# A router that searches by wider digits, and masks ahead of states, in a vision tower on one core

## The chip, the cores and the metric

The kernel runs on one core of one Trainium2 chip. The core has a matrix engine (TensorE, PE in the profile), three engines for elementwise work (VectorE or DVE, ScalarE or ACT, GpSimd or POOL), a queue engine that issues DMAs (SyncE or SP), an on-chip memory of 128 partitions, and PSUM, into which TensorE writes. Every engine works through its own instructions in order; they wait for each other by semaphores. The metric is the device time of one execution in microseconds (us).

## The reference

The input is `x`, eight images of 64 channels by 64 by 64. What is computed, cut to what matters here:

```python
h = L0_tok(x)                      # dynamic 3x3 involution, 64*64 = 4096 tokens per image, 64 wide
h = concat([cls_tok, h])           # one class token in front
h = h + retention(layernorm(h))    # Q, K rotated; (Q K^T * decay) V, causal
h = h + ffn(layernorm(h))

def ffn(x):                        # mixture of depths: half of the tokens are worked on
    weights = x @ wr + br          # one router weight per token
    k = int(0.5 * s)
    _, idx = top_k(weights, k)
    sel_idx = idx[:, :k - 1]
    sel = take(x, sel_idx)
    y = gelu(sel @ w1 + b1) @ w2 + b2
    y = y * weights[sel_idx]
    return zeros_like(x).at[sel_idx].set(y) + x
```

The reshape of the involution's output takes the 64 channels by 64 rows as the 4096 tokens and the 64 columns as the features. So each image has 4097 tokens, and the router must find the 2047 tokens of greatest weight, ties broken by position.

## The kernel before

**Tiling and stages.** Images go in pairs, four pairs in all (`NPAIR`). A pair passes three stages. The *involution* cuts the image into 13 strips of five rows (`NG`). The *retention* walks 16 slots of two chunks of 128 tokens (`NSLOT`, `CH`), for both images of the pair. The *FFN* walks 16 steps of two chunks (`NQ`) and computes every token; the router only sets the factor (`wsel`) by which each token's result is multiplied, zero for those not selected. `walk` interleaves: the retention of pair i, then the involution of pair i+1 beside the router's beginning for pair i, then the FFN of pair i beside the router's rest. The last pair has no involution beside it: its router and its FFN stand alone. Each engine has its own loops, written out in this order by hand; `at(j, n, m)` is the semaphore value that stands for the m-th event of pair j.

**Retention, per slot k.** On TensorE: `project(k)`, `score(k-2)`, `from_state(k-3)`, `turn(k-1)`, `keys_values(k-1)`, `output(k-3)`. On VectorE: `rotate(k)` (three instructions, L918 to L920), `states(k-1)` (two, L951, which wait for `keys_values(k-1)`), `mask_scores(k-2)` (L957, waits for `score(k-2)`), `add_residual(k-3)` (L965, waits for `output(k-3)`). In slots 6, 10 and 14 a layer norm's `ln_sum` (L749, L751) follows, in slots 9 and 13 an `ln_var` (L756, L758). ScalarE reads V after `rotate(k)` (`read_v`, L643) and the turned Q and K (L667). `project(k+1)` waits for `rotate(k)` and `read_v(k)`, since they read the one PSUM region that it writes. GpSimd's `add_terms(k)` (L490, L491) follows `rotate(k)`, and `turn(k)` waits for it.

**The router.** A weight is turned into an integer key whose order is the weight's; its upper 16 bits become `hi`, its lower 16 `lo` (both as floats, plus one). The greatest `hi` that at least `TOPK` tokens reach is found digit by digit from the top, then the same for `lo` among the tokens whose `hi` is equal. A digit has two bits, so there are `NDIG` = 8 digits for `hi` (steps 0 to 7) and 8 for `lo` (steps 8 to 15). In each step VectorE

- takes the last step's counts (`take_digit`: L1059 compares counts with `TOPK`, L1061 adds up to the new `best`),
- makes three thresholds for each of the two images (`next_thresholds`, L1043),
- compares 33 keys of each partition with each threshold (`ask_digit`: L1051, 2 x 3 x 33 = 198 elements) and adds each row up (L1054, into `part`),

and TensorE's `count(j, n)` (L1178) sums `part` over the partitions by two matmuls with a matrix of ones. At step 8 `low_halves` (L1036 to L1039) makes `lo` first. Step 16 counts the keys above the found one, step 17 marks the ties, `router_select` ranks them and makes `wsel`. In all `NREQ` = 18 counts.

**Where the counts stand.** Steps 0 to 4 go at strips 8 to 12 of the next pair's involution (`FIRST_ASKING`), behind that strip's `mask_taps`, step 5 right after it (`NEARLY`). TensorE's `count(0)` to `count(3)` stand in its strip loop. In the FFN, `ffn` on VectorE runs steps 6 to 17 in order, with the next pair's `ln_sum` after steps 7 to 10, `centre` after step 10 and `ln_var` after steps 10 to 13. On TensorE one count stands in every FFN step behind the first matmuls (`hidden`, L1391), from `count(4)` at step 0; from step 9 (`TWICE`) a second one in the middle of the output matmuls (L1424). In the last pair counts go two to an FFN step from step 4 (`LATE`). A count that isn't ready holds up all that stands behind it on TensorE. After `router_select` come the `result` pieces (L996, L1001), which need `wsel` and the FFN's output (`yraw`, read by ScalarE, L700), and the stores.

**What limits the FFN's other end.** The next pair's tokens come by DMA (`X`), pass `ln_sum`, `centre`, `square`, `ln_var` and GpSimd's `root` and `normalise`, and are turned by `fill` (L1190) from FFN step 8 on.

## Time and profile before

| what | us |
|---|---|
| median of three runs | 712.97 (710.53 to 713.09) |
| the profiled execution | 713.59 |
| span of its trace | 711.7 |

| engine | busy us of the span | share |
|---|---|---|
| PE (matmul) | 594.5 | 84% |
| DVE | 507.9 | 71% |
| POOL | 359.7 | 51% |
| ACT | 342.8 | 48% |

The chain of work that ended last runs over PE for 42% of the span, over DVE for 20%, over POOL for 16%; 15% is put down to nothing that the profile shows. In a line of the timeline the first number is the start in us from the span's start, the second the time of the group in us; in square brackets is how long the engine stood idle before it and what released it. A line number is that of the kernel before.

### The profile page before, as it was taken

How to read it: one execution, taken by the hardware profiler on the slowest of the kernel's cores; microseconds unless marked ns; L12 is line 12 of the kernel's file. 1: busy time of each engine (PE TensorE's matmuls, PEld its weight loads, DVE VectorE, ACT ScalarE, POOL GpSimd, SP SyncE). 2: the span in 40 equal slices, each digit the busy share in tenths (PEclk: the TensorE clock that was granted, in tenths of full speed). 3: DMA queues.
4: the chain of work that ended last, by engine and by line, in shares of the span. 5: the costliest groups of instructions: out<-in, count | busy, mean ns of one | idle time of the engine just before them, and what ended most of it. 6: DMA issues, size and time to landing. Idle time of an engine off the chain costs nothing.

```text
span 711.7 us, 21875 instructions
## 1 busy us (share of the span) xinstructions
PE 594.5 (84%) x8824; PEld 457.2 (64%) x8824; DVE 507.9 (71%) x1249; ACT 342.8 (48%) x652; POOL 359.7 (51%) x255
## 2 busy tenths in 40 slices
PE   3893489899988899899889899999888899866785
PEld 1482367757766677757767677757766677754564
DVE  1146768966787778966786768966787768957677
ACT  3742324466557533476556533476556522233343
POOL 0002735799139154899039044899039044879100
PEclk9996599999999999999999989999999989988899
DMA  5325101001151411001141411001150410000005
GB/s 181 126 86 145 59 2 61 2 2 60 61 121 61 91 32 62 2 2 66 64 112 61 91 32 61 3 2 67 59 116 2 90 32 2 2 2 1 1 2 120
DMA packets 77672, 38.13 MB, mean 54 GB/s; under 512 B 69382, under 2 KB 76166, under 8 KB 76294
## 3 DMA queue, kind: packets, MB, share of 16 engines
q1 hardware_dynamic: 77314, 36.02, 18.1%
q8 instruction: 72, 1.18, 0.7%
q10 hardware_dynamic: 260, 0.72, 0.3%
q14 instruction: 26, 0.21, 0.1%
HBM read 19.95 MB, written 16.78 MB: 52 GB/s over the span
## 4 chain that ended last, share of the span: by engine, by line
PE 42%; DVE 20%; POOL 16%; issue 15%; DMA 4%; ACT 2%; POOLq 1%; SPq 0%; DVEq 0%
POOL st L463 8%; PE ps L1223 6%; PE ps L1243 4%; PE pa L1170 4%; PE pa L1258 4%; POOL xn L467 4%; DVE st L749 4%; PE ps L1269 4%; PE pt L1279 3%; PE ps L1304 2%; PE ps L1213 2%; PE ps L1290 2%; PE ps L1312 2%; DVE st L756 2%; PE ps L1391 2%
## 5 line engine op out<-in xcount | busy, mean ns | idle before, releaser
L490 POOL TENSOR_TENSOR qk<-terms 128x256 f32<-128x256 f32 x64 | 47.9, 748 | 140.1 <-DVE terms L920 138.6
L463 POOL TENSOR_TENSOR st<-st,half 128x16 f32<-128x16 f32 x32 | 94.9, 2969 | 20.1 <-DVE st L758 19.8
L643 ACT ACTIVATE V<-pa 128x256 f32<-128x256 f32 x64 | 24.6, 384 | 151.5 <-DVE terms L920 151.5
L686 ACT ACTIVATE terms<-ps,b1t 128x512 f32<-128x512 f32 x128 | 80.6, 684 | 31.5 <-PE ps L1391 31.5
L458 POOL TENSOR_TENSOR xn<-X,st 128x1024 f32<-128x1024 f32 x23 | 43.8, 1903 | 79.4 <-DVE st L751 79.3
L1258 PE MATMUL pa<-wproj,xT 64*128 64x192 f32 x512 | 63.3, 367 | 24.4 <-ACT V L643 22.8
L786 DVE TENSOR_TENSOR taps<-ps,cst 126x320 f32<-126x320 f32 (+1 forms) x104 | 45.6, 480 | 51.1 <-PE ps L1223 50.8
L1424 PEld LDWEIGHTS pa<-w2t,terms 128*64 128x64 f32 x2048 | 75.7, 143 | 9.6 <-issue 1.3
L1424 PE MATMUL pa<-w2t,terms 128*64 128x64 f32 x2048 | 76.7, 228 | 0.0
L1391 PE MATMUL ps<-xT,w1t 64*128 64x256 f32 x512 | 76.0, 418 | 0.0
L1258 PEld LDWEIGHTS pa<-wproj,xT 64*128 64x128 f32 x512 | 43.9, 198 | 31.1 <-issue 26.8
L918 DVE TENSOR_TENSOR terms<-pa,cos_t 128x512 f32<-128x512 f32 x64 | 44.1, 689 | 23.7 <-PE pa L1258 22.5
L467 POOL TENSOR_TENSOR xn<-xn,st 128x1024 f32<-128x1024 f32 x27 | 52.1, 1929 | 1.5
L1391 PEld LDWEIGHTS ps<-xT,w1t 64*128 64x128 f32 x512 | 46.3, 195 | 8.1 <-ACT xT L653 0.3
L700 ACT ACTIVATE yraw<-pa 128x256 f32<-128x256 f32 x64 | 24.6, 384 | 52.6 <-PE pa L1424 43.7
L957 DVE TENSOR_TENSOR scores<-ps,cst 128x512 f32<-128x512 f32 x64 | 43.8, 684 | 8.4 <-PE ps L1269 8.4
L1415 PE MATMUL pa<-b2t,cst 128*64 128x256 f32 x256 | 42.8, 413 | 8.2 <-ACT terms L686 8.2
L491 POOL TENSOR_TENSOR qk<-terms 128x256 f32<-128x256 f32 x64 | 48.0, 750 | 0.0
L951 DVE SCALAR_TENSOR_TENSOR P<-P,ps 128x64 f32<-128x64 f32 x128 | 28.0, 219 | 27.2 <-PE ps L1290 24.7
L598 ACT ACTIVATE y<-pa,bn 128x160 f32<-128x160 f32 (+1 forms) x96 | 43.2, 570 | 8.8 <-PE pa L1170 8.5
L1269 PE MATMUL ps<-QKT 64*128 64x128 f32 x512 | 46.0, 296 | 0.9 <-DVE scores L957 0.8
L1279 PE MATMUL pt<-cst,qk 128*128 128x128 f32 x256 | 43.6, 295 | 3.2 <-POOL qk L491 3.2
(165 smaller groups left out, 1277.2 us busy)
## 6 DMA issues: line engine op xcount, KB each, us to landing
X<-h_scratch SPq DMA_DIRECT2D x32, 256.0 KB, 3.9
out_dram<-yraw SPq DMA_DIRECT2D x32, 256.0 KB
h_scratch<-strip SPq DMA_DIRECT2D x48, 160.0 KB, 1.8
sq<-in_x_dram SPq DMA_DIRECT2D x7, 1024.0 KB, 5.0
yraw<-in_x_dram SPq DMA_DIRECT2D x1, 1024.0 KB, 7.5
cos_t<-in_position_tables_dram SPq DMA_DIRECT2D x1, 1024.0 KB, 7.3
sin_t<-in_position_tables_dram SPq DMA_DIRECT2D x1, 1024.0 KB, 9.4
cst<-in_small_constants_dram ACTq DMA_DIRECT2D x1, 695.0 KB
```

Source lines behind the costliest of these rows:

```text
L463: nc.gpsimd.tensor_tensor(st[:, q, 4, :], st[:, q, 3, :], half[:, 0:2 * CQ], ALU.pow).then_inc(s_rstd, 1)
L467: nc.gpsimd.tensor_tensor(quarter(xn, q), quarter(xn, q), each_feature(stat(q, 4)), ALU.mult).then_inc(s_norm, 1)
L490: nc.gpsimd.tensor_tensor(o[:, :, 0, :, :], a[:, :, 0, :, :], b[:, :, 0, :, :], ALU.subtract)
L491: nc.gpsimd.tensor_tensor(o[:, :, 1, :, :], a[:, :, 1, :, :], b[:, :, 1, :, :], ALU.add).then_inc(s_qk, 1)
L686: nc.scalar.activation(hid[:, k % 2, h, :, :], ps[:, 2 * (k % 2):2 * (k % 2) + 2, 256 * h:256 * h + 256], ACT.Gelu_apprx_tanh, bias=b1t[:, ...
L786: nc.vector.tensor_tensor(taps[0:K, g % 2, u, 0:nh, :].rearrange("p h (b w) -> p h b w", w=WS), ps[0:K, u, 0:nh * W].rearrange("p (h b w) ...
L918: nc.vector.tensor_tensor(to1, src, table(cos_t, 4), ALU.mult)
L1258: last = mm(projected[:, 2 * u:2 * u + 2, :, c, :], xT[us, 2 * t + c, :], wproj[us, :, :, :], start=True, stop=True)
L1269: last = mm(ps[:, u, 128 * c:128 * c + 128], QKT[r, t % QRING, c, 1, :], QKT[r, t % QRING, c, 0, :], start=True, stop=True)
L1279: last = nc.tensor.transpose(pt[:, 128 * (2 * c + a):128 * (2 * c + a) + 128], src[:, a, c, :], const("ident"))
L1391: last = mm(ps[:, 2 * (k % 2) + u, 256 * h:256 * h + 256], w1t[us, 128 * h:128 * h + 128], xT[us, 2 * k:2 * k + 2, :].rearrange("p c l -> ...
L1424: last = mm(pa[l:l + 64, q % 2, 128 * c + 64 * u:128 * c + 64 * u + 64], hid[:, q % 2, h, u, 128 * c + l:128 * c + l + 64], w2t[:, h, :], ...
```

## The change

Three things change, all in VectorE's and TensorE's lists of work.

1. Digits. `BITS = (3, 3, 3, 3, 2, 2)`: the 16 bits of each half are found by four digits of three bits and two of two. A three-bit digit asks for seven thresholds at once (`asked_at_once`), so L1051 compares 2 x 7 x 33 = 462 elements, L1054 adds up 14 rows, and a count's matmuls have 14 columns for 6. There are 12 digit steps for 16, `NREQ` is 14 for 18, and `low_halves` comes at step 6 for step 8.
2. `NEARLY`, `TWICE`, `LATE` and the steps behind which the layer norm's parts stand keep their numbers.
3. In the retention `mask_scores(k-2)` goes ahead of `states(k-1)` in every slot.

```diff
-                    ("rep", 27), ("spread", 128), ("valid", 2 * COLS), ("digits", 6),
+                    ("rep", 27), ("spread", 128), ("valid", 2 * COLS), ("digits", 7),
...
-        cmp3 = qk[:, 0, 0:6 * COLS].rearrange("p (u k c) -> p u k c", u=2, k=3)
+        def reached(k):
+            return qk[:, 0, 0:2 * k * COLS].rearrange("p (u k c) -> p u k c", u=2, k=k)
...
-        part = sb("part", [128, 2, 3], bf16)
+        part = sb("part", [128, 14], bf16)
...
+        def asked_at_once(n):
+            return 2 ** BITS[n % NDIG] - 1 if n < 2 * NDIG else 1
+
+        def unit(n):
+            return float(2 ** sum(BITS[n % NDIG + 1:]))
...
-        NDIG = 8
+        BITS = (3, 3, 3, 3, 2, 2)
+        NDIG = len(BITS)
         NREQ = 2 * NDIG + 2
...
-        NCHAIN = 87
+        NCHAIN = 71
...
                     if 1 <= k < NSLOT:
                         rotate(j, k)
-                    if 1 <= k < NSLOT:
-                        states(j, k - 1)
                     if 0 <= k - 2 < NSLOT:
                         mask_scores(j, k - 2)
-                    if k == NSLOT:
+                    if 1 <= k <= NSLOT:
                         states(j, k - 1)
...
             def ask_digit(j, n, vals):
 
-                shape = [128, 2, 3, COLS]
-                link(j, nc.vector.tensor_tensor(cmp3, vals[:, :, :].unsqueeze(2).broadcast_to(shape),
+                k = asked_at_once(n)
+                shape = [128, 2, k, COLS]
+                link(j, nc.vector.tensor_tensor(reached(k), vals[:, :, :].unsqueeze(2).broadcast_to(shape),
                                                 thresholds(j, n).unsqueeze(3).broadcast_to(shape), ALU.is_ge))
...
-                link(j, nc.vector.tensor_scalar(choices(j, n)[:, :, 1:4], counts(j, n), float(TOPK),
-                                                float(4 ** (NDIG - 1 - n % NDIG)), ALU.is_ge, ALU.mult))
-                link(j, nc.vector.tensor_reduce(best(j, n + 1), choices(j, n), AX.X, ALU.add))
+                k = asked_at_once(n)
+                link(j, nc.vector.tensor_scalar(choices(j, n)[:, :, 1:1 + k], counts(j, n), float(TOPK), unit(n),
+                                                ALU.is_ge, ALU.mult))
+                link(j, nc.vector.tensor_reduce(best(j, n + 1), choices(j, n)[:, :, 0:1 + k], AX.X, ALU.add))
...
-                        last = mm(counts(j, n)[hs], ones_b[:, hs], part[:, :, :], start=True, stop=True)
+                        last = mm(counts(j, n)[hs], ones_b[:, hs], part[:, 0:2 * asked_at_once(n)], start=True, stop=True)
```

The places of counts, thresholds and choices within their PSUM bank move apart to make room.

## Rows read from the trace of the kernel before

**Rows 1.** Timeline, PE, second pair's retention: a projection that waited.

```profile
284.81 0.92 PE L1258 MATMUL pa<-wproj,xT 64*128 64x192 f32 x8 [0.83 <-ACT V L643]
```

**Rows 2.** Timeline, DVE and PE, one slot of that retention and the next's start.

```profile
279.13 0.41 DVE L920 TENSOR_TENSOR terms<-pa,sin_t 128x256 f32<-128x256 f32 x1
...
280.00 0.64 PE L1312 MATMUL ps<-V,scores 128*64 128x64 f32 x16
...
280.21 0.48 DVE L951 SCALAR_TENSOR_TENSOR P<-P,ps 128x64 f32<-128x64 f32 x2 [0.67 <-PE ps L1290]
...
281.21 0.41 DVE L965 TENSOR_TENSOR X<-ps,X 128x256 f32<-128x256 f32 x1
...
281.54 1.21 DVE L756 TENSOR_REDUCE st<-yraw 128x16 f32<-128x1024 f32 x1
...
282.89 0.69 DVE L918 TENSOR_TENSOR terms<-pa,cos_t 128x512 f32<-128x512 f32 x1
```

**Rows 3.** Groups by line, DVE: shapes, count | busy us, mean ns | idle before.

```profile
L1054 DVE TENSOR_REDUCE part<-qk 128x6 bf16<-128x198 f32 x64 | 23.0, 359 | 2.2
...
L1051 DVE TENSOR_TENSOR qk<-lo,pt 128x198 f32<-128x198 f32 x32 | 11.6, 362 | 1.1
...
L749 DVE TENSOR_REDUCE st<-X 128x16 f32<-128x1024 f32 x32 | 38.9, 1216 | 2.6 <-DMA X<-h_scratch 2.1
```

**Rows 4.** Timeline, last pair's FFN, two steps of the router.

```profile
681.66 0.20 PE L1178 MATMUL pt<-part,ones_b 128*64 128x6 bf16 x2 [0.45 <-DVE part L1054]
...
681.90 0.17 DVE L1059 TENSOR_SCALAR pt<-pt 128x6 f32<-128x6 f32 x1 [0.29 <-PE pt L1178]
...
682.91 0.36 DVE L1054 TENSOR_REDUCE part<-qk 128x6 bf16<-128x198 f32 x1
...
683.37 0.20 PE L1178 MATMUL pt<-part,ones_b 128*64 128x6 bf16 x2
...
685.03 0.20 PE L1178 MATMUL pt<-part,ones_b 128*64 128x6 bf16 x2 [0.49 <-DVE part L1054]
```

**Rows 5.** Timeline, DVE, last pair: first and last instruction of step 8.

```profile
677.38 0.17 DVE L1059 TENSOR_SCALAR pt<-pt 128x6 f32<-128x6 f32 x1 [0.29 <-PE pt L1178]
...
679.58 0.36 DVE L1054 TENSOR_REDUCE part<-qk 128x6 bf16<-128x198 f32 x1
```

**Rows 6.** Timeline, PE, first pair's FFN: counts at steps 2, 3, 4, 7, 9.

```profile
197.20 0.20 PE L1178 MATMUL pt<-part,ones_b 128*64 128x6 bf16 x2
...
199.81 0.20 PE L1178 MATMUL pt<-part,ones_b 128*64 128x6 bf16 x2
...
204.19 0.20 PE L1178 MATMUL pt<-part,ones_b 128*64 128x6 bf16 x2 [1.71 <-DVE part L1054]
...
214.63 0.20 PE L1178 MATMUL pt<-part,ones_b 128*64 128x6 bf16 x2 [2.23 <-DVE part L1054]
...
224.48 0.20 PE L1178 MATMUL pt<-part,ones_b 128*64 128x6 bf16 x2 [1.23 <-DVE part L1054]
```

**Rows 7.** Line L1038: duration ns min/median/max, first and last start.

```profile
L1038 DVE SCALAR_TENSOR_TENSOR lo<-key,cmp x4: 228/1229/1230, 201.5 to 678.3; 128x66 f32<-128x66 int32 x4
```

**Rows 8.** Timeline, POOL, first pair's FFN: its first work there.

```profile
200.76 1.90 POOL L458 TENSOR_TENSOR xn<-X,st 128x1024 f32<-128x1024 f32 x1 [20.84 <-DVE st L751]
```

**Rows 9.** Timeline, second pair's involution: router step 3 asked, and counted.

```profile
189.20 0.36 DVE L1054 TENSOR_REDUCE part<-qk 128x6 bf16<-128x198 f32 x1
...
190.52 0.20 PE L1178 MATMUL pa<-part,ones_b 128*64 128x6 bf16 x2
```

**Rows 10.** Busy us by stretch, after a wait in the second FFN; clock near the end.

```profile
364.00:366.00 2.00, 2.00 (x24) 1.71 (x21) 1.86 (x7) 0.38 (x1) 1.80 (x1) 0.50 0.01 2
```

**Rows 11.** Timeline, DVE and ACT, last pair: results begin, last FFN piece, end.

```profile
697.36 0.67 DVE L996 TENSOR_TENSOR yraw<-yraw,wsel 128x512 f32<-128x512 f32 x1
...
704.40 0.38 ACT L700 ACTIVATE yraw<-pa 128x256 f32<-128x256 f32 x1 [1.05 <-PE pa L1424]
...
707.36 0.69 DVE L1001 TENSOR_TENSOR yraw<-yraw,base 128x512 f32<-128x512 f32 x1
```

More of the change, by code:

```diff
@@ L106, in small_constants @@
     put("valid", 128, v)
-    put("digits", 128, np.tile(np.arange(1.0, 4.0), (128, 2)))
+    put("digits", 128, np.tile(np.arange(1.0, 8.0), (128, 1)))
     return c
@@ L310, in counts @@
         def counts(j, n):
-            return router_bank(j, n)[:, 6 * (n % 2):6 * (n % 2) + 6].rearrange("p (u k) -> p u k", k=3)
+            k = asked_at_once(n)
+            return router_bank(j, n)[:, 14 * (n % 2):14 * (n % 2) + 2 * k].rearrange("p (u k) -> p u k", k=k)
         def thresholds(j, n):
-            return router_bank(j, n)[:, 12:18].rearrange("p (u k) -> p u k", k=3)
+            k = asked_at_once(n)
+            return router_bank(j, n)[:, 28:28 + 2 * k].rearrange("p (u k) -> p u k", k=k)
         def choices(j, n):
-            return router_bank(j, n)[:, 24 + 8 * (n % 2):32 + 8 * (n % 2)].rearrange("p (u k) -> p u k", k=4)
+            at0 = 48 + 16 * (n % 2)
+            return router_bank(j, n)[:, at0:at0 + 16].rearrange("p (u k) -> p u k", k=8)
+        def asked_at_once(n):
+            return 2 ** BITS[n % NDIG] - 1 if n < 2 * NDIG else 1
+        def unit(n):
+            return float(2 ** sum(BITS[n % NDIG + 1:]))
         def best(j, n):
@@ L1041, in next_thresholds @@
             def next_thresholds(j, n):
+                k = asked_at_once(n)
                 link(j, nc.vector.scalar_tensor_tensor(
-                    thresholds(j, n), const("digits").rearrange("p (u k) -> p u k", k=3),
-                    float(4 ** (NDIG - 1 - n % NDIG)), choices(j, n)[:, :, 0:1].broadcast_to([128, 2, 3]),
+                    thresholds(j, n), const("digits")[:, 0:k].unsqueeze(1).broadcast_to([128, 2, k]),
+                    unit(n), choices(j, n)[:, :, 0:1].broadcast_to([128, 2, k]),
                     ALU.mult, ALU.add))
             def ask_digit(j, n, vals):
-                shape = [128, 2, 3, COLS]
-                link(j, nc.vector.tensor_tensor(cmp3, vals[:, :, :].unsqueeze(2).broadcast_to(shape),
+                k = asked_at_once(n)
+                shape = [128, 2, k, COLS]
+                link(j, nc.vector.tensor_tensor(reached(k), vals[:, :, :].unsqueeze(2).broadcast_to(shape),
                                                 thresholds(j, n).unsqueeze(3).broadcast_to(shape), ALU.is_ge))
                 with nc.allow_low_precision("counts up to COLS are exact in bfloat16"):
-                    nc.vector.tensor_reduce(part[:, :, :], cmp3, AX.X, ALU.add).then_inc(s_cmp, 1)
+                    nc.vector.tensor_reduce(part[:, 0:2 * k].rearrange("p (u k) -> p u k", k=k), reached(k),
+                                            AX.X, ALU.add).then_inc(s_cmp, 1)
             def take_digit(j, n):
                 dve.wait_ge(s_cnt, at(j, NREQ, n + 1))
-                link(j, nc.vector.tensor_scalar(choices(j, n)[:, :, 1:4], counts(j, n), float(TOPK),
-                                                float(4 ** (NDIG - 1 - n % NDIG)), ALU.is_ge, ALU.mult))
-                link(j, nc.vector.tensor_reduce(best(j, n + 1), choices(j, n), AX.X, ALU.add))
+                k = asked_at_once(n)
+                link(j, nc.vector.tensor_scalar(choices(j, n)[:, :, 1:1 + k], counts(j, n), float(TOPK), unit(n),
+                                                ALU.is_ge, ALU.mult))
+                link(j, nc.vector.tensor_reduce(best(j, n + 1), choices(j, n)[:, :, 0:1 + k], AX.X, ALU.add))
             def router_step(j, n):
@@ L1078, in router_step @@
                     with nc.allow_low_precision("counts up to COLS are exact in bfloat16"):
-                        nc.vector.tensor_reduce(part[:, :, 0:1].rearrange("p u k -> p (u k)"), cmp[:, :, :],
+                        nc.vector.tensor_reduce(part[:, 0:2], cmp[:, :, :],
                                                 AX.X, ALU.add).then_inc(s_cmp, 1)
@@ L1090, in router_select @@
                 dve.wait_ge(s_cnt, at(j, NREQ, NREQ))
-                inside, totals = pt[:, 64:64 + 2 * COLS], pt[:, 192:192 + 2 * COLS]
+                inside, totals = pt[:, 96:96 + 2 * COLS], pt[:, 192:192 + 2 * COLS]
                 for u in range(2):
@@ L1177, in count @@
                     if n < NREQ - 1:
-                        last = mm(counts(j, n)[hs], ones_b[:, hs], part[:, :, :], start=True, stop=True)
+                        last = mm(counts(j, n)[hs], ones_b[:, hs], part[:, 0:2 * asked_at_once(n)], start=True, stop=True)
                     else:
-                        mm(pt[hs, 64:64 + 2 * COLS], tri_b[:, hs], ties, start=True, stop=True)
+                        mm(pt[hs, 96:96 + 2 * COLS], tri_b[:, hs], ties, start=True, stop=True)
                         last = mm(pt[hs, 192:192 + 2 * COLS], ones_b[:, hs], ties, start=True, stop=True)
```

## The prediction

> **What bounds the kernel now.** I read the chain of waits first. It changes engines by stage, so no single engine's busy share decides, and I went through the stages with the timeline, asking of each where TensorE stands idle and for whom.
>
> In the retention TensorE works without a gap in most slots. The gaps stand where VectorE has a layer norm step: a projection then waits 0.83 us for ScalarE's read of V, which waits for the rotation [rows 1]. There are five such gaps of 0.8 to 1.0 us in each of the first three retentions (after slots 6, 9, 10, 13, 14); in the last one the fifth is a wait for GpSimd. Rows 2 show how the late rotation comes about: VectorE ends a rotation at 279.54, stands idle 0.67 until `keys_values` is done, then does states, mask, residual and the norm step, and starts the next rotation at 282.89. It could have started at 281.5: `output` ends at 280.64 and the projection behind it takes 0.92 [rows 1, 2].
>
> In the FFN beside the router TensorE waits for counts that VectorE has not asked in time: 1.71, 2.23 and 1.23 us in the first pair [rows 6]; the other two pairs have waits at the same places. In the last pair VectorE and TensorE hand each other the router's steps to and fro, and then VectorE's eight results, back to back from 697.36 to 708.05, set the end [rows 11].
>
> **Mask ahead of states.** Nothing is added or removed. In a slot in which TensorE has no gap VectorE's 0.67 us of waiting is idle anyway, so there the swap is worth nothing. In a slot with a norm step the mask fills the wait: it runs from about 279.46 to 280.14, states start at 280.21 as before, since `keys_values` frees them, and 0.40 later the residual could start. It needs `output`, which ends at 280.64 [rows 2], so it starts at 280.69 where it started at 281.21. That is 0.52 earlier, and so are the norm step and the next rotation; the gap of 0.83 shrinks to 0.31. In a slot that follows with a norm step of its own, VectorE has no wait to fill, so the gain holds but isn't doubled. So: one gain in each of three clusters (slot 6; 9 and 10; 13 and 14), 3 x 0.52 = 1.56 a retention, 4 x 1.56 = 6.2 us. GpSimd's parts hang on the rotation and move with it. States come 0.6 later, and `keys_values` of the next slot needs them, but that is over 2 us off. Bounds: nothing, if the residual or GpSimd holds the slot after all, and 4 x 3 x 0.67 = 8.0, if the whole wait is won. I take 6.2, since all three rows that free the residual are seen.
>
> **A three-bit step.** A plain step takes from 681.90 to 683.27, 1.37 us, and count to next step is 0.24 [rows 4]. The comparison goes from 198 to 462 elements. Its 362 ns [rows 3] and the 690 ns of the rotation's first product of 512 [rows 2] make 1.04 ns an element, so 275 ns more. The adding up, 359 ns for 198 and 1216 for 1024 elements [rows 3], has the same slope: 274 more. The three small instructions go from 6 or 8 elements to 14 or 16, some 8 ns each. A three-bit step is 1.37 + 0.57 = 1.94 us; the count's two matmuls, 0.20 with 6 columns [rows 4], I leave as they are; with 14 they can't be more than 0.3 longer by proportion, and TensorE's next work overlaps them. Per half that is 4 x 1.94 + 2 x 1.37 = 10.5 us against 8 x 1.37 = 11.0. So VectorE's work hardly changes; what goes is four turns between the engines per pair, and what comes is a longer one each time that TensorE waits.
>
> **In the strips.** Step 0 is waited for (TensorE's first count stands idle for VectorE), and it is 0.55 longer: +0.55. Steps 1 to 3 are not: step 3's sums ended at 189.56, its count ran at 190.52 [rows 9], 0.96 to spare, and 0.57 fits into it each time, because each step waits for its strip. Cost 0.55 per pair, at most 0.9 if the strips' masks behind the longer steps come late.
>
> **In the FFN beside the router.** TensorE does a step without a wait in 199.81 - 197.20 = 2.61 us [rows 6]. The low halves now come at step 6 and so at the FFN's third count. In the last pair the step with them takes 677.38 to 679.94, 2.56 us [rows 5]; with three bits 3.13. In the three pairs before, L1038 in it took 1.23 us and not 0.23 [rows 7]. It started at 201.52 and ended 0.1 us after GpSimd's centring, 200.76 to 202.66, did [rows 7, 8]. GpSimd had then stood idle for 20 us [rows 8], so at its new place, near 196, L1038 meets nothing and costs 0.23.
>
> The Trainium skill's page "SBUF — State Buffer", section "SBUF: two separate sides", says that VectorE and GpSimd share one pair of ports by an exclusive lock, and that a VectorE instruction with two inputs in SBUF is shut out while GpSimd holds it. This trace agrees, with the 0.1 us just named. If the slow L1038 had another cause, it would stay slow, and the sum would be 3 x 1.0 us less good.
>
> Waits anew, by VectorE's work between two counts against 2.61 us (a `ln_sum` or `ln_var` with its small follower is 1.3, [rows 3]):
> - count 6: 0.29 + 3.13 against a step and the handover, 2.7: 0.7 (before: none);
> - count 8: `ln_sum` and a three-bit step, with the slack of the count before: 0.3 (before 1.71);
> - count 9: `ln_sum` and a three-bit step, 3.2: 0.5 (before none);
> - count 11: `ln_sum`, `centre`, `ln_var` and a two-bit step, 5.3: 2.4 (before 2.23);
> - the second counts of FFN steps 9 to 11 are gone: 1.23 of wait and about 0.6 of TensorE's own time.
>
> Before 5.17 + 0.6, after 3.9: 1.85 gained per pair, less the 0.55 from the strips: 1.3. The tokens' path (`ln_sum` to `fill`) ends 0.5 later for the same reason; only the first `fill` notices, and it is inside these numbers. In the second and third pair more is to be had: TensorE's clock fell after such waits, to the lower of its two levels, 1.2 GHz for 2.4 [rows 10]; three stretches of it, each worth up to 1.7 us. The waits that stay can bring them back. I take 3 x 1.3 = 3.9, between 1.0 (a stretch in each pair) and 6.4 (none).
>
> **The last pair.** Here each FFN step has two counts. Before, a turn was 1.71 where TensorE's own work set it and 1.66 where VectorE's did [rows 4]. With three bits every turn is VectorE's: 2.23. Adding up turn by turn, against the count of the same number before: count 0 stands 0.55 later, count 1 1.0, counts 3 to 5 1.5 (two-bit turns lose nothing), count 6 with the low halves 3.2, counts 7 to 11 3.8. Four counts fewer at 1.7 are 6.8, so the last count comes 3.0 earlier, and results could start 2.5 us sooner (VectorE's last small steps are no shorter). But it stands two FFN steps further ahead: TensorE then has those two steps, 2 x 2.6 [rows 6], still to do, and its last output comes 5.2 - 3.0 = 2.2 later than now. ScalarE's last read moves from 704.40 to 706.6, the last result needs it, and VectorE has caught up: end at 706.6 + 0.4 + 1.4 = 708.4 against 708.05 [rows 11]. So +0.4 us, where the router alone would have given -2.5. Bounds -2.5 and +3 (if the clock falls once more in the longer waits).
>
> **Sum.** -6.2 - 3.9 + 0.4 = -9.7 us. The profiled execution took 713.59, 1.9 of it outside the span, which stays; 713.6 - 9.7 = 703.9. It lay 0.6 above the median of the runs, 712.97, so I forecast 703.3 for the median.
>
> **Rivals.**
> - *Only the swap pays.* The router's work is the same in sum and its waits just move: FFN gain eaten by strips, clock and last pair. For it: waits of 2.4 stay at count 11. Against: the second counts do go. -6.2: 706.8. Chance 0.15.
> - *Only the router pays.* The slot's end is held by `output` or by GpSimd's `add_terms` queued behind its long `root`, so the next gap grows by what the first lost. Against it: every gap's releaser is the rotation. -3.5: 709.5. Chance 0.08.
> - *The clock stays up.* No low stretch in the three FFNs, and small waits early in the retention go too: -13 to -14, 699.5. Chance 0.10.
> - *Slower.* Waits for long steps let TensorE's clock fall in all four FFNs. At 1.2 GHz an FFN step of 2.61 costs 2.6 more; to undo 9.7 and lose another 3.6 it takes five such steps more than before, over one in each FFN, and most of all in the last, where TensorE waits 0.5 to 1.8 us in nine turns running. From six steps on it is slower by over 0.5%: 717. Against it: in the last pair now, with a wait of half a microsecond in every FFN step, the clock stays up for most of the stretch. Chance 0.03. The Trainium skill's page "TensorE: Matmul & The Clock Gate", section "HAM oscillation — how this bites in real kernels", describes just this, bursts of matmuls between waits that fall back to the lower clock; rows 10 agree for one stretch, with its granted 0.50.
>
> The forecast itself, 700.5 to 706, has 0.64.
>
> **How the numbers follow.** The range of 698.5 to 708.5 takes in the forecast, the swap alone and the clock that stays up, and leaves out most of the other two and the tails: 8 in 10. About 0.5%, 3.6 us, is what a measurement of this kernel can tell from no change, so faster means under 709.4. Faster: 0.64 + 0.15 + 0.10 and about a third of the router's case, 0.92. Same: the rest of that case, 0.05. Slower 0.03.
>
> **What would show it.** In the retention of the changed kernel L957 follows L920 without idle time, L951 still waits a little, and the gap before the projections after slots 6, 9 and 13 is near 0.3 to 0.45, while those after 10 and 14 stay near 0.85. L1051 takes near 637 ns in eight of twelve steps. L1038 takes 0.23 in all pairs. In the FFN a new wait of 0.7 stands before the third count, that of 2.2 to 2.4 stays, and from FFN step 9 none. In the last pair L700 ends the chain, not the results back to back. I am wrong if the gaps after 9 and 13 stay at 0.83, if the strips lose over 1 us, or if rows like those of low clock fill the last FFN.

## The result

The changed kernel takes 701.8 us in the median (700.4 to 704.2) against 713.0 of the kernel before in the same session: a ratio of 0.985, 95% interval 0.980 to 0.989. In a second session with more runs it was 702.1 against 713.7, ratio 0.983 (0.981 to 0.986). The forecast was 703.3, range 698.5 to 708.5. The time came out within 1.5 us of it, but the new order gave 5.7 us more than its term and the strips cost 2.9 us more than theirs.

The profiled execution of after took 702.04 us, with a span of 698.5 us (before: 713.59 and 711.7). This table cuts the two spans at TensorE's first matmul of each stage. In brackets is what was lost to the low clock: one minus the granted clock, summed over the stage. It is not the time that the stage got longer by: the second FFN of before, with 3.4 lost, is no longer than the third, with 1.7. Two kernels of the experiments below stand beside them.

| stage, us (lost to low clock) | before | after | mask first alone | digits alone |
|---|---|---|---|---|
| first retention | 56.9 (1.3) | 54.0 (1.1) | 55.6 (4.9) | 58.8 (5.0) |
| second retention | 57.4 (1.7) | 55.7 (3.4) | 54.6 (3.4) | 58.7 (3.4) |
| third retention | 57.9 (3.4) | 54.8 (3.4) | 54.6 (3.4) | 58.2 (3.4) |
| last retention, up to the FFN | 73.2 (6.2) | 69.0 (5.1) | 69.8 (6.4) | 72.5 (4.9) |
| three involutions up to the first count | 37.1, 37.1, 37.1 | 37.6, 37.6, 37.6 | 37.1, 37.1, 37.1 | 37.6, 37.6, 37.6 |
| their strips from the first count on | 9.3, 9.3, 9.3 | 9.3, 12.2 (3.3), 9.3 | 9.3, 9.3, 9.3 | 9.3, 12.2 (3.3), 9.3 |
| first FFN | 54.7 (0.0) | 53.9 (1.7) | 55.8 (1.7) | 53.9 (1.7) |
| second FFN | 55.7 (3.4) | 52.6 (0.0) | 55.9 (1.7) | 52.6 (0.0) |
| third FFN | 55.8 (1.7) | 54.3 (1.7) | 55.9 (1.7) | 53.9 (1.7) |
| last FFN to the end of the span | 72.4 | 72.5 | 72.4 | 72.6 |

So from before to after: the start 0.5 less, the four retentions 11.9 less (forecast 6.2), the involutions with their strips 4.5 more (forecast 1.65), the three FFNs 5.4 less (forecast 5.55), the last FFN to the end 0.1 more (forecast 0.4). Together -13.2 us. The execution is only 11.6 shorter, since 3.6 us of it lie outside the span for 1.9 before (1.8 to 2.1 in the other three runs of after).

**The retention.** Timeline of after, PE and DVE, the slot that answers to [rows 2] and the two gaps behind it (start us, duration, engine, line, tiles, in brackets the idle time before and who ended it). L930 to L932 are the rotation, L969 the mask, L963 the states, L977 the residual, L1272 the projection, L1283 `score`:

```profile
275.28 0.41 DVE L932 TENSOR_TENSOR terms<-pa,sin_t 128x256 f32<-128x256 f32 x1
275.61 0.68 DVE L969 TENSOR_TENSOR scores<-ps,cst 128x512 f32<-128x512 f32 x1
276.21 0.46 DVE L963 SCALAR_TENSOR_TENSOR P<-P,ps 128x64 f32<-128x64 f32 x2
276.62 0.42 DVE L977 TENSOR_TENSOR X<-ps,X 128x256 f32<-128x256 f32 x1
...
273.38 0.92 PE L1272 MATMUL pa<-wproj,xT 64*128 64x192 f32 x8
...
276.50 0.92 PE L1272 MATMUL pa<-wproj,xT 64*128 64x192 f32 x8
277.25 0.61 PE L1283 MATMUL ps<-QKT 64*128 64x128 f32 x8
...
280.22 0.92 PE L1272 MATMUL pa<-wproj,xT 64*128 64x192 f32 x8 [0.53 <-ACT V L655]
284.29 0.92 PE L1272 MATMUL pa<-wproj,xT 64*128 64x192 f32 x8 [0.87 <-ACT V L655]
```

The mask now runs right behind the rotation, the states right behind the mask, and the gap of 0.83 [rows 1] is 0.53. The other change was not forecast: the slot from 273.38 to 276.50 has no gap in either kernel, and it takes 3.12 us where before took 3.34. Before's rows show what was there. PEld are the weight loads of the same matmuls; L957 is the mask, L1269 `score`, L1290 `keys_values`:

```profile
277.22 0.92 PE L1258 MATMUL pa<-wproj,xT 64*128 64x192 f32 x8
...
279.71 0.45 PE L1290 MATMUL ps<-V,qk 128*64 128x64 f32 x8
...
280.56 0.92 PE L1258 MATMUL pa<-wproj,xT 64*128 64x192 f32 x8
280.61 0.68 DVE L957 TENSOR_TENSOR scores<-ps,cst 128x512 f32<-128x512 f32 x1
...
281.41 0.55 PEld L1269 LDWEIGHTS ps<-QKT 64*128 64x128 f32 x8 [0.22 <-issue]
...
281.44 0.72 PE L1269 MATMUL ps<-QKT 64*128 64x128 f32 x8
...
283.06 0.45 PE L1290 MATMUL ps<-V,qk 128*64 128x64 f32 x8
```

`score` comes 0.12 us behind the end of the mask of the slot before, whose tile it overwrites. The profile counts TensorE as busy there, since the projection's modelled end covers the wait; it shows only as 0.22 us of idle weight load put down to "issue". The steps close a ring: `keys_values` at 279.71, states at 280.21 [rows 2], mask at 280.61, `score` at 281.44, `from_state`, the transposes (`turn`), and `keys_values` again at 283.06, 3.35 us later. The projection has no part in it. With the mask ahead of the states the mask is out of the ring, and `score` (277.25) comes 0.96 us behind the mask's end (276.29). All of this retention is so: in nine slots of before `score` (the matmul) starts 0.15 us behind the end of the mask; in after it never comes less than 0.69 us behind it while projections run.

**The strips and the clock.** Timeline and busy time by stretch (busy us and count of PE, PEld, DVE, ACT, POOL, then the granted clock, the DMA share and GB/s) of after, second involution:

```profile
336.07 0.22 PE L1192 MATMUL pa<-part,ones_b 128*64 128x14 bf16 x2 [1.86 <-DVE part L1066]
...
332.00:334.00 2.00, 2.00 (x28) 1.64 (x22) 1.86 (x5) 1.20 (x3) 1.06 (x1) 1.00 0.21 77
336.00:338.00 2.00, 1.93 (x21) 1.76 (x22) 1.90 (x7) 0.44 (x1) 0.00 (x0) 0.50 0.03 8
...
344.00:346.00 2.00, 2.00 (x30) 1.56 (x31) 1.90 (x6) 1.17 (x3) 0.00 (x0) 1.00 0.09 32
```

The same strip in before:

```profile
340.85 0.20 PE L1178 MATMUL pa<-part,ones_b 128*64 128x6 bf16 x2 [1.31 <-DVE part L1054]
...
341.00:343.00 2.00, 2.00 (x34) 1.72 (x32) 1.74 (x7) 1.04 (x2) 0.00 (x0) 1.00 0.00 0
```

The first count waits 1.86 us for the longer step 0 (before: 1.29 to 1.31). From 335.9, at the end of that wait, to 342.7 the granted clock is 0.50, the lower of TensorE's two levels, 1.2 GHz for 2.4. The strip takes 12.2 us for 9.3.

**The FFN beside the router.** Timeline of after, PE, the first pair's counts 5 to 11, which answer to [rows 6]; below, the lines of the comparison and of the low halves (count: ns min/median/max, first and last start):

```profile
191.65 0.20 PE L1192 MATMUL pt<-part,ones_b 128*64 128x6 bf16 x2 [0.48 <-DVE part L1066]
195.05 0.20 PE L1192 MATMUL pt<-part,ones_b 128*64 128x14 bf16 x2 [0.65 <-DVE part L1066]
197.73 0.20 PE L1192 MATMUL pt<-part,ones_b 128*64 128x14 bf16 x2
200.48 0.20 PE L1192 MATMUL pt<-part,ones_b 128*64 128x14 bf16 x2
203.67 0.20 PE L1192 MATMUL pt<-part,ones_b 128*64 128x14 bf16 x2 [0.43 <-DVE part L1066]
206.35 0.20 PE L1192 MATMUL pt<-part,ones_b 128*64 128x6 bf16 x2
211.51 0.20 PE L1192 MATMUL pt<-part,ones_b 128*64 128x6 bf16 x2 [2.45 <-DVE part L1066]
...
L1063 DVE TENSOR_TENSOR qk<-lo,pt x24: 360/636/637, 193.7 to 674.4; 128x462 f32<-128x462 f32 x16, 128x198 f32<-128x198 f32 x8
L1048 DVE SCALAR_TENSOR_TENSOR lo<-key,cmp x4: 228/228/228, 192.8 to 662.2; 128x66 f32<-128x66 int32 x4
```

Waits of 0.65, 0.43 and 2.45 stand where 0.7, 0.5 and 2.4 were forecast. The 0.3 forecast for count 8 is not there; the 0.48 at count 5 was there before. L1048, L1038 before [rows 7], is 0.23 in all pairs.

**The end.** Timeline of after, ACT and DVE: the last read of the FFN and the last results, which answer to [rows 11]:

```profile
692.97 0.38 ACT L712 ACTIVATE yraw<-pa 128x256 f32<-128x256 f32 x1 [1.05 <-PE pa L1438]
...
680.77 0.67 DVE L1006 TENSOR_TENSOR yraw<-yraw,wsel 128x512 f32<-128x512 f32 x1
...
693.38 0.69 DVE L1006 TENSOR_TENSOR yraw<-yraw,wsel 128x512 f32<-128x512 f32 x1 [2.60 <-ACT yraw L712]
694.11 0.69 DVE L1011 TENSOR_TENSOR yraw<-yraw,base 128x512 f32<-128x512 f32 x1
```

The results begin earlier, catch up with TensorE and wait for ScalarE's last read; TensorE's own last stage, from its first matmul to its last, is 1.9 us longer (66.96 against 65.08), and the end stays where it was. The last count comes 3.3 us earlier in its stage (3.0 forecast), and 5.2 us more stand between it and ScalarE's last read, as forecast.

### The profile page after: what moved, and what is told of

Read it like the earlier page. It is cut to its first block, busy times and chain, and to the rows that moved or that the text cites. A ratio compares the mean times of both kernels' runs of the same rounds, so it can differ in the third digit from the quotient of the medians.

```text
span 698.5 us, 21731 instructions
## 1 busy us (share of the span) xinstructions
PE 588.5 (84%) x8792; PEld 459.2 (66%) x8792; DVE 510.2 (73%) x1169; ACT 342.5 (49%) x652; POOL 363.2 (52%) x255
## 4 chain that ended last, share of the span: by engine, by line
PE 42%; DVE 23%; POOL 16%; issue 14%; DMA 2%; ACT 2%; POOLq 1%; SPq 0%; DVEq 0%
POOL st L475 8%; PE ps L1237 6%; PE ps L1257 5%; PE pa L1184 5%; PE pa L1272 5%; DVE st L761 4%; POOL xn L479 4%; PE pt L1293 3%; PE ps L1227 2%; PE ps L1283 2%; PE ps L1326 2%; DVE qk L1063 2%; PE ps L1405 2%; DVE st L768 2%; PE ps L1304 2%
## 5 line engine op out<-in xcount | busy, mean ns | idle before, releaser
L475 POOL TENSOR_TENSOR st<-st,half 128x16 f32<-128x16 f32 x32 | 96.9, 3031 | 17.8 <-DVE st L770 17.5
L1272 PE MATMUL pa<-wproj,xT 64*128 64x192 f32 x512 | 62.9, 365 | 20.8 <-ACT V L655 19.4
L1405 PE MATMUL ps<-xT,w1t 64*128 64x256 f32 x512 | 77.6, 425 | 0.0
L930 DVE TENSOR_TENSOR terms<-pa,cos_t 128x512 f32<-128x512 f32 x64 | 44.2, 691 | 34.0 <-PE pa L1272 32.0
L1272 PEld LDWEIGHTS pa<-wproj,xT 64*128 64x128 f32 x512 | 43.6, 197 | 27.4 <-issue 22.7
L479 POOL TENSOR_TENSOR xn<-xn,st 128x1024 f32<-128x1024 f32 x27 | 53.6, 1986 | 1.5
L969 DVE TENSOR_TENSOR scores<-ps,cst 128x512 f32<-128x512 f32 x64 | 43.7, 682 | 7.9 <-PE ps L1283 7.9
L712 ACT ACTIVATE yraw<-pa 128x256 f32<-128x256 f32 x64 | 24.6, 384 | 45.2 <-PE pa L1438 37.1
L1237 PE MATMUL ps<-y,gen_w 64*126 64x128 f32 (+3 forms) x624 | 45.9, 280 | 0.5 <-DVE taps L798 0.5
L1237 PEld LDWEIGHTS ps<-y,gen_w 64*126 64x126 f32 (+1 forms) x624 | 38.8, 186 | 9.5 <-issue 9.5
```

Source lines behind the costliest of these rows:

```text
L475: nc.gpsimd.tensor_tensor(st[:, q, 4, :], st[:, q, 3, :], half[:, 0:2 * CQ], ALU.pow).then_inc(s_rstd, 1)
L479: nc.gpsimd.tensor_tensor(quarter(xn, q), quarter(xn, q), each_feature(stat(q, 4)), ALU.mult).then_inc(s_norm, 1)
L930: nc.vector.tensor_tensor(to1, src, table(cos_t, 4), ALU.mult)
L1237: last = mm(dst[:, rh:nh:3, :], gen_w[us, rh, 0:K], y3[us, HS * g + rh:HS * g + nh:3, :], start=True, stop=True)
L1272: last = mm(projected[:, 2 * u:2 * u + 2, :, c, :], xT[us, 2 * t + c, :], wproj[us, :, :, :], start=True, stop=True)
L1405: last = mm(ps[:, 2 * (k % 2) + u, 256 * h:256 * h + 256], w1t[us, 128 * h:128 * h + 128], xT[us, 2 * k:2 * k + 2, :].rearrange("p c l -> ...
```

## Experiments

**Each part alone.** The mask first:

```diff
-                    if 1 <= k < NSLOT:
-                        states(j, k - 1)
                     if 0 <= k - 2 < NSLOT:
                         mask_scores(j, k - 2)
-                    if k == NSLOT:
+                    if 1 <= k <= NSLOT:
                         states(j, k - 1)
```

> The kernel before with one edit alone: VectorE masks the scores of slot k-2 ahead of the states of slot k-1; the router still asks eight digits of two bits. Theory of the trace of after: the swap is worth 2.9 us in each retention, in two parts. In the slots without a norm step TensorE's score waited 0.22 us for the mask of the slot before (slots of 3.34 us become 3.12 us), and the gaps before a projection behind a norm step shrink by 0.3 us more; 4 retentions give -11.5, so 701.5 us, a ratio near 0.984. The prediction's term was -6.2, all of it in the gaps of the norm steps: 706.8 us, ratio 0.991. If the gain in the slots came from the router, the slots stay at 3.34 us here.

Measured: 700.7 against 714.7, ratio 0.981 (0.977 to 0.985). The order alone gives the whole gain. Its slots are those of after (3.12 us, gaps of 0.54 and 0.66), so the digits had no part in them. In its profiled execution the four retentions are 10.8 us shorter than before's, though they lose 18.1 us to the low clock there for 12.6.

The digits alone, the rest of the diff:

> The changed kernel with the order of VectorE's states and mask put back: the digits of three bits alone. The prediction's term: strips +0.55 and feed-forward -1.85 in three pairs, +0.4 in the last, together -3.5: 709.5 us, ratio 0.995. Theory of the trace of after: its stages with the router's work sum to -1.7, since stretches of low clock moved into two of them: 711.3 us, ratio 0.998. The retention's slots stay at 3.34 us by both.

Measured: 713.4 against 714.7, ratio 0.999 (0.997 to 1.001): nothing that can be told from no change. The table of stages says why. At equal low clock (1.7 us lost) its FFNs take 53.9 where before takes 55.8, 1.9 each as forecast. Against these 5.7 stand 1.65 in the strips, as forecast, and 2.9 for the stretch of low clock in one strip. In this profile the retentions are 2.8 us longer as well, with the slots of before (3.34) and 16.8 us lost to the low clock for 12.6; no run shows that the digits bring that.

**Is the hidden wait the whole story?** In the kernel before the transposes go ahead of `score`, so that the mask is done when `score` comes:

```diff
+                        if k >= 1:
+                            turn(j, k - 1)
                         if k >= 2:
                             score(j, k - 2)
                         if k >= 3:
                             from_state(j, k - 3)
                         if k >= 1:
-                            turn(j, k - 1)
                             keys_values(j, k - 1)
```

> The kernel before, with VectorE's order and the router untouched: in TensorE's slots the transposes of the keys (turn) go ahead of score and from_state, so that the mask of the slot before is long done when score comes. Theory of the hidden wait (0.22 us in each of eight slots of a retention, 0.08 in a ninth): the slots of 3.34 us become 3.12 us with the old order on VectorE, 1.84 us in each retention, -7.4 together: 705.6 us, ratio 0.990; the gaps before the projections behind a norm step stay near 0.83 us. Rival: the slot of 3.34 us is VectorE's or ScalarE's own round, and TensorE's wait for the mask only takes up slack: the wait shows up at another line, and the time stays at 713, ratio 1.000.

Measured: 717.5 against 714.7, ratio 1.005 (1.003 to 1.007): the expectation failed, the slots stay at 3.32. Timeline, PE, PEld and POOL (L1279 is `turn`, L491 the add that gives it its input):

```profile
281.07 0.73 POOL L491 TENSOR_TENSOR qk<-terms 128x256 f32<-128x256 f32 x1
281.09 0.92 PE L1258 MATMUL pa<-wproj,xT 64*128 64x192 f32 x8
...
281.94 0.42 PEld L1279 LDWEIGHTS pt<-cst,qk 128*128 128x128 f32 x4 [0.22 <-POOL qk L491]
...
284.17 0.73 POOL L491 TENSOR_TENSOR qk<-terms 128x256 f32<-128x256 f32 x1
...
284.41 0.92 PE L1258 MATMUL pa<-wproj,xT 64*128 64x192 f32 x8
...
285.26 0.42 PEld L1279 LDWEIGHTS pt<-cst,qk 128*128 128x128 f32 x4 [0.23 <-issue]
```

The wait for the mask is gone (`score` comes 0.7 us behind its end), and 0.22 us of idle weight load stand before the transposes instead. The profile puts it down to GpSimd in one of these two slots, but there is no wait in it: the transposes start 0.85 us behind the projection's start in every plain slot of this retention, whether GpSimd's add ended 0.13 or 0.41 us before them. Where they do wait for it, in the slots that begin behind a gap, they start 0.05 or 0.06 us behind its end. So 3.32 us is what TensorE's own work takes in this order, and the test can't tell whether the wait for the mask had set the slot. The time lost stands in two of those slots, 3.47 and 3.64 us for 3.12, 0.9 in each retention.

A second try kept TensorE's order and released `score` half a mask earlier. The other half of the masked tile is filled from constants, so this kernel leaves half of the scores out:

```diff
-                nc.vector.tensor_tensor(RT[:, t % 2, :, :, :],
-                                        ps[:, 0:2, 0:256].rearrange("p u (c n) -> p u c n", c=2),
-                                        const("cmask").unsqueeze(1).unsqueeze(1).broadcast_to([128, 2, 2, 128]),
-                                        ALU.mult).then_inc(s_ret, 1)
+                both = const("cmask").unsqueeze(1).broadcast_to([128, 2, 128])
+                nc.vector.tensor_tensor(RT[:, t % 2, :, 0, :], ps[:, 0:2, 0:128], both, ALU.mult).then_inc(s_half, 1)
+                nc.vector.tensor_tensor(RT[:, t % 2, :, 1, :], both, both, ALU.mult).then_inc(s_ret, 1)
...
-                pe.wait_ge(s_ret, at(j, NSLOT, t))
+                pe.wait_ge(s_half, at(j, NSLOT, t))
```

> The kernel before; the mask is made of two operations of 128x256: the first masks the first half of the scores and releases TensorE's next score, the second fills the other half of the masked tile from constants, so half of the scores are left out. VectorE works about 0.14 us longer in each slot (two of 0.41 us by the residual's row of the same size, for one of 0.68), but the score is released 0.27 us earlier. Theory of the hidden wait: the slots of 3.34 us become 3.12 us (0.22 us in some eight slots of a retention, less 0.14 in the three gaps behind norm steps): -1.4 in each retention, 709 us, ratio 0.992. Rival, that VectorE's own round sets the slot: 3.34 becomes 3.48, +0.14 in twelve slots of four retentions, 721 us, ratio 1.009.

Measured: 718.8 against 713.7, ratio 1.008 (1.005 to 1.010), near the rival's 721. Timeline, PEld and PE (L1304 is `from_state`):

```profile
285.30 0.58 PEld L1269 LDWEIGHTS ps<-QKT 64*128 64x128 f32 x8
286.22 0.35 PEld L1304 LDWEIGHTS ps<-P,QKT 64*64 64x64 f32 x16 [0.34 <-issue]
...
286.25 0.46 PE L1304 MATMUL ps<-P,QKT 64*64 64x64 f32 x16 [0.18 <-DVE X L965]
```

`score` no longer waits, but the next step, `from_state`, waits for the residual, which is queued behind the longer mask. The plain slots are 3.12 to 3.17 where no such wait follows and 3.35 to 3.41 where one does, and the gaps behind norm steps grow to 1.14. Neither theory as put forward fits: the slot is neither one wait nor VectorE's occupancy (it idles 0.36 us in this slot). That it is the round between the two engines was the reading left.

That round has a plain test: shorten it on TensorE and leave VectorE's old order alone. `from_state` goes behind `keys_values`:

```diff
                         if k >= 2:
                             score(j, k - 2)
+                        if k >= 1:
+                            turn(j, k - 1)
+                            pe.wait_ge(s_h2, at(j, NSLOT, k - 3))
+                            keys_values(j, k - 1)
                         if k >= 3:
                             from_state(j, k - 3)
-                        if k >= 1:
-                            turn(j, k - 1)
-                            keys_values(j, k - 1)
                         if k >= 3:
                             output(j, k - 3)
```

> The kernel before, VectorE's order and the router untouched; in TensorE's slots from_state goes behind keys_values (which takes over its wait for the residual). Theory of the ring: a slot of 3.34 us is one round of keys_values, states, mask, score, from_state, turn, keys_values, in which the projection has no part; from_state's 0.40 us leaves that round, 2.94 us, and TensorE's own 3.12 us sets the slot. The gaps behind norm steps begin at the end of keys_values and shrink by 0.4 us. Some 6 slots by 0.22 and 3 by 0.4 to 0.5 in each retention: -2.6, -10.5 together, 703 us, ratio 0.985, with states still ahead of the mask. Rival, that VectorE's occupancy sets the slot and the mask has to move: 3.34 stays, 713.7 us. Third way, as with the transposes put first: the turn, now 0.4 us earlier, waits for GpSimd instead, slots of 3.3.

Measured: 706.3 against 713.8, ratio 0.989 (0.986 to 0.992). Timeline, PE, two slots and the next start:

```profile
277.68 0.92 PE L1258 MATMUL pa<-wproj,xT 64*128 64x192 f32 x8
278.43 0.61 PE L1269 MATMUL ps<-QKT 64*128 64x128 f32 x8
...
279.56 0.45 PE L1290 MATMUL ps<-V,qk 128*64 128x64 f32 x8
279.94 0.46 PE L1304 MATMUL ps<-P,QKT 64*64 64x64 f32 x16
280.33 0.69 PE L1312 MATMUL ps<-V,scores 128*64 128x64 f32 x16
280.94 0.92 PE L1258 MATMUL pa<-wproj,xT 64*128 64x192 f32 x8
...
284.67 0.92 PE L1258 MATMUL pa<-wproj,xT 64*128 64x192 f32 x8 [0.39 <-ACT V L643]
```

With states still ahead of the mask, `score` doesn't wait (it comes 0.57 us behind the mask's end), the gap of 0.83 is 0.39, and the slot with the norm step takes 3.73, as in after. The plain slot is 3.27, not 3.12, and TensorE has no wait in it: its own work is 0.15 longer in this order (0.38 us from `keys_values` to the next start for 0.28, 0.61 from `output` to the projection for 0.57). So the round is what set the slots of before, and TensorE's own work sets these. The forecast gain of 10.5 was 7.5: in a retention five plain slots win 0.07 or 0.08, three with a norm step 0.51, and two that took 3.12 lose 0.15, 1.6 us for 2.6.

The same edit on the best kernel so far (below), where the mask is out of the round already:

> The changed kernel with the digits 2, 3, 3, 3, 3, 2, the last counts from quarter 5 on (691.4 us), and from_state behind keys_values as well. Theory of the ring: with the mask ahead of the states the round is already shorter than TensorE's own 3.12 us, so that nothing is left to win: 691.4, within 1 us; if from_state late still helps the gaps of 0.53 us behind norm steps, up to 0.4 us in 3 of them per retention: 686.6 us.

Measured: 699.3, ratio 0.979 (0.976 to 0.981), where 691.4 was expected: 7.9 us are lost. Its plain slots are 3.27 for 3.12, seven or eight in each retention, some 4.5 us together: I had left TensorE's own price for this order out. The rest stands in stages that lost more to the low clock than in the kernel without the edit (the first FFN, the third and the last retention); whether the order brings that isn't shown. The gaps are those above (0.39), and the slots with a norm step take 3.73 with either remedy or with both: the two don't add up there, they remove the same thing.

**The digits' place.** On the changed kernel the two-bit digits go to the first and the last place, so that step 0 in the strips is short again:

```diff
-        BITS = (3, 3, 3, 3, 2, 2)
+        BITS = (2, 3, 3, 3, 3, 2)
```

> The changed kernel with the two-bit digits at the first and the last place: bits 2, 3, 3, 3, 3, 2 instead of 3, 3, 3, 3, 2, 2. Step 0, which stands in the strips of each of three pairs, gets three thresholds again: the wait at the first count there falls from 1.85 to 1.3 us, and the last low half's first step in the feed-forward is short again (-0.5 at count 6), while the fifth step becomes a long one (+0.5, part of it beside matmuls). Sum by those waits: -0.55 in each of three pairs, -1.6: 700.2 us against 701.8. If the low clock of the second feed-forward (335 to 343 us of the profile of after, 3.4 us lost) comes from the longer wait, it goes too: 697 us. Rival: the low clock follows no single wait and moves elsewhere: 700 to 702.

Measured: 697.9 against 714.7, ratio 0.977 (0.973 to 0.980), some 5 us better than after by the ratios. The wait at the first count is back at 1.29, the involutions at 37.1, and no strip has a low clock.

All the profiles together bear on that. In the four kernels with the long step 0 (after in both sessions, the digits alone, and one below) the wait was 1.83 to 1.86, and TensorE's clock was low around its end or behind it in 5 of 12 strips, at a cost of 1.5 or 2.9 us each (10.8 or 12.2 us for 9.3). In the other ten (before among them) the wait was 1.27 to 1.31, and the clock was low in none of their 30 strips, all of which take 9.33 or 9.34. Two of these ten differ from a kernel with the long wait by nothing but the digits' place (this one from after, the fastest one below from the one with after's digits). So the long step is what brings it, but not each time. What decides when was not found.

**The last FFN.** With 14 counts in place of 18 they can begin one FFN step later (the expectations call a step a quarter):

```diff
-        TWICE, LATE = 9, 4
+        TWICE, LATE = 9, 5
```

> The changed kernel; in the last feed-forward TensorE asks the router's counts from quarter 5 on instead of 4 (14 counts instead of 18 now have to fit). Theory: that feed-forward is 1.9 us longer than before (66.96 against 65.08 us) because TensorE reaches the longer first steps too early, waits 3.71 us at the first count and comes back at the low clock for longer; asked one quarter later the first wait goes and the stage comes to 65 us or less: -2, 699.8 us. Rival: VectorE's chain of steps sets the stage and the waits only move to its end, 701.8 us or more.

Measured: 698.0, ratio 0.978 (0.975 to 0.980); after beside it in the same session 702.1. Timelines, PE, the first counts of the last FFN, of after, then of this kernel:

```profile
649.66 0.22 PE L1192 MATMUL pt<-part,ones_b 128*64 128x14 bf16 x2 [3.71 <-DVE part L1066]
651.93 0.22 PE L1192 MATMUL pt<-part,ones_b 128*64 128x14 bf16 x2 [0.19 <-DVE part L1066]
```

```profile
652.03 0.20 PE L1192 MATMUL pt<-part,ones_b 128*64 128x14 bf16 x2 [0.35 <-DVE part L1066]
654.27 0.20 PE L1192 MATMUL pt<-part,ones_b 128*64 128x14 bf16 x2 [1.02 <-DVE part L1066]
```

The first wait falls from 3.71 to 0.35, and TensorE's stage from 66.96 to 62.5 us, with 5.0 us lost to the low clock for 10.2. Whether the shorter list makes this possible was asked of the kernel before:

> The kernel before; in the last feed-forward the counts are asked from quarter 5 on instead of 4. If the gain of the same edit on the changed kernel (66.95 to 62.53 us of that stage, -4.4) belongs to the shorter list of 14 counts, the 18 counts here end too late and nothing is won or some time is lost: 713 to 716 us. If it belongs to the start alone (here the first count waits 3.96 us too), the stage shrinks from 65.08 to near 62.5: 711 us.

Measured: 711.7 against 713.8, ratio 0.997 (0.994 to 0.999). TensorE's stage shrinks here too, 65.1 to 60.2, but from its last matmul to the end of the span it is 9.9 us for 7.4: the router ends late, and the results after it. So the later start pays in both, and half of it is given back with 18 counts. On after that tail is 5.5 us with either start.

Both edits together:

> Both edits on the changed kernel: two-bit digits at the first and the last place (2, 3, 3, 3, 3, 2), and the last feed-forward's counts from quarter 5 on. If the two are independent: 697.85 of the first alone, less what the later counts give (67.86 us of that stage against 65.08 in the kernel before, so up to -2.8): 695.1 us. If the last stage is set by VectorE's chain: 698.

Measured: 691.4 against 713.7, ratio 0.970 (0.967 to 0.973). It is the fastest kernel here and beats both given ones. Beside it the same with the digits of before:

> The kernel before with the mask ahead of the states and with the last feed-forward's counts from quarter 5 on; eight digits of two bits. It stands beside the kernel with the digits 2, 3, 3, 3, 3, 2 and both of these edits (691.4 us), so that the difference is what the digits are worth when their longest step stands in no strip. Sum of the two edits alone (-13.9 and -2.1 us): 697.7 us, and the digits are worth 6.3 us. By the stages of the traces (-2 in each of three feed-forwards and the end of the last pair) the same; if the digits are worth nothing even so, 691.4.

Measured: 698.9 against 715.0, ratio 0.977 (0.974 to 0.979). By the two ratios the digits are worth some 4.7 us, give or take 2.8, once no long step stands at the first count in the strips; 2.3 of it stands in the last FFN, where 18 counts end late. In the given change they were worth nothing.

The changed kernel timed again:

> The changed kernel again, timed in more rounds beside the kernel before, to say what the digits are worth on top of the order (700.7 us alone). By the stages of the traces at equal low clock the digits give -2 in each of three feed-forwards, +0.55 in each of three strips, +2.9 for one stretch of low clock in one strip and +1.9 in the last feed-forward: near 0, so 700 to 702 us, ratio 0.980 to 0.985. By the prediction's term of -3.5: 697 us.

Measured: 702.1 against 713.7, ratio 0.983 (0.981 to 0.986), where the order alone had 0.981 (0.977 to 0.985).

A second tile for the scores, the most direct way to take `score`'s wait away, was not tried.

## Why the prediction was right in sum and wrong in two terms

- **Mask ahead of states: -6.2 forecast, -11.9 in the retentions of after, and about -14 (11 to 16) by the runs of the order alone.** The three clusters behaved as worked out: in the third retention their slots go from 4.37, 4.25 and 4.24 to 3.86, 3.73 and 3.73, 1.54 us together for 1.56. The gaps shrink less than that (0.83 to 0.53, not 0.31; the sign named was 0.3 to 0.45), since TensorE's work before them ends earlier too. The step that failed is the sentence "In a slot in which TensorE has no gap VectorE's 0.67 us of waiting is idle anyway, so there the swap is worth nothing." TensorE did wait in those slots, 0.22 us for the mask, and VectorE's wait and TensorE's were two ends of one round. In the third retention it is 0.2 us in each of five plain slots, and 0.64 in the fourth slot, where TensorE waits for the mask too. The prediction read the gaps of the PE rows only; `score`'s distance from the end of the mask in [rows 2]'s slot would have shown it.
- **That the residual starts at the end of `output`, states as before:** right. `output` ends at 276.57 in after's slot and the residual starts at 276.62. States don't wait any more, where a little was forecast.
- **A three-bit step:** the comparison takes 636 ns where 637 was worked out.
- **Strips: +0.55 each forecast.** It is 0.54 in each involution (37.08 to 37.62). What was missed is the clock behind that wait: I had looked for it in the FFNs and in the last pair, but took the strips' longer wait as a bare 0.55. In the profile of after it is 2.9 us in one of three strips. "If the strips lose over 1 us" was named as a sign of error, rightly.
- **FFN: 1.85 each forecast.** At equal low clock it is 1.9 (55.8 to 53.9); the 5.4 of the table include one stretch of low clock fewer, 3.4 us lost for 5.1. L1048 at 0.23 in all pairs, with no work of GpSimd beside it, bears out the reading that GpSimd's centring had held L1038. The Trainium skill's page "SBUF — State Buffer", section "SBUF: two separate sides", says that a VectorE instruction with two inputs in SBUF and a GpSimd instruction that reads SBUF lock each other out, whole instruction by whole instruction. The trace agrees: 1.23 us in the three places beside the centring, 0.23 in the five away from it.
- **Last pair: +0.4 forecast, +0.1 measured,** with the end on ScalarE's last read, as described. That 3.7 us of wait at its first count could be saved by a later start (4 us) was not seen, though the four counts fewer were.
- **Rivals.** "Only the swap pays" came closest in kind, and for the reason that it gave, the digits' gain eaten by the strips and the clock. Its price was too small by the missed round. "The clock stays up" did not happen: low stretches remain in after's FFNs, retentions and one strip (44.8 us lost over the span, 40.7 before).

Two errors of opposite sign, 5 to 8 us too little for the order and 2 to 3 us too much for the router, left the total right within 1.5 us. That it came so close is luck.

## What to carry to other kernels

Where two engines hand work to and fro inside a slot, add up the round (from one step's start to the same step's next start) before judging a wait of one of them as idle: a wait that both show is the round's, and moving a step out of it helps until one engine's own work sets the slot. Time the new order of steps too: here two others cost TensorE 0.15 and 0.2 us of its own in each slot. A busy row isn't proof that an engine didn't wait; compare the start of each step with the end of what it needs. When a longer step is put where the matmul engine waits for it, count the clock that may fall behind the wait too, and try the same digits in another order.

## What the hardware showed that was not expected

One wait of 1.83 to 1.86 us in a stretch otherwise full of matmuls went with a granted clock of 0.50 in 5 of 12 cases. It fell between 0.2 us before the end of the wait and 1.2 us behind it, for 3.4 or 6.8 us. With waits of 1.27 to 1.31 at the same place it never fell in 30. The Trainium skill's page "TensorE: Matmul & The Clock Gate", section "HAM oscillation — how this bites in real kernels", tells of a kernel whose clock falls at each of its repeated waits for data. Here a single wait in a strip was enough, and not each time.

Also, the same matmuls in another order took 3.27 or 3.32 us a slot for 3.12, with no wait in any of the three. The rows name the tile of each group (64*128, 64*64, 128*128, 128*64): the two slower orders change it five times a slot, the faster one four times. That this is the cause was not tested.
